# Matmuls on zeros where TensorE waits, and another order of the first unit, the second attention and the last routing, in a two-layer gated cross-attention network

**Trace summary.** One profiled execution on the slowest core, in us unless ns is written; L12 is line 12 of the kernel. 1 busy time (PEld: TensorE's weight loads), 2 busy tenths in 40 slices (PEclk: granted clock), 3 DMA queues, 4 the chain that ended last, 5 costly groups with the idle time before them and its releaser, 6 DMA issues.

```text
span 300.2 us, 7061 instructions
## 1 busy us (share of the span) xinstructions
PE 256.6 (85%) x2872; PEld 215.3 (72%) x2872; DVE 190.8 (64%) x476; ACT 109.9 (37%) x187; POOL 70.5 (23%) x83
## 2 busy tenths in 40 slices
PE   0769989999999999899999899457987869488794
PEld 0648777788898887699999799336776657466673
DVE  1455898975539889943667744746598652666643
ACT  3355545456234553412344343061542342111210
POOL 2346382655326324200102200300220100111000
PEclk9999999999999999999999999756799577799799
DMA  7409500300000016985950033003400000000101
GB/s 224 126 10 303 174 3 3 125 19 3 2 0 3 2 22 81 115 293 190 161 121 2 0 107 105 1 0 118 96 2 2 2 2 2 0 1 0 37 2 35
DMA packets 13712, 18.72 MB, mean 62 GB/s; under 512 B 2280, under 2 KB 9832, under 8 KB 13552
## 3 DMA queue, kind: packets, MB, share of 16 engines
q1 hardware_dynamic: 13536, 18.01, 23.9%
q10 hardware_dynamic: 144, 0.26, 0.4%
HBM read 13.55 MB, written 4.72 MB: 61 GB/s over the span
## 4 chain that ended last, share of the span: by engine, by line
PE 66%; DVE 17%; issue 9%; POOL 4%; ACT 2%; DMA 1%; POOLq 0%; DVEq 0%
PE OC L1090 8%; PE MB L951 5%; PE SP L1011 5%; PE MB L1050 5%; PE TP L1020 4%; PE OC L1033 4%; PE MB L953 4%; PE MB L952 4%; DVE NM L819 3%; PE MB L1161 3%; PE MB L1165 2%; PE TP L1202 2%; PE OC L1039 2%; DVE S_sb L674 2%; PE SP L951 2%
## 5 line engine op out<-in xcount | busy, mean ns | idle before, releaser
L388 POOL TENSOR_TENSOR S_sb<-S_sb,nmax 128x512 f32<-128x512 f32 x32 | 33.2, 1039 | 39.9 <-DVE nmax L683 39.9
L775 DVE SCALAR_TENSOR_TENSOR x_sb<-OC,gate,x_sb 128x128 f32<-128x128 f32 x64 | 18.0, 344 | 26.7 <-PE OC L1090 26.6
L1090 PEld LDWEIGHTS OC<-f_w,hid 128*128 128x128 f32 x256 | 30.9, 191 | 1.3
L1090 PE MATMUL OC<-f_w,hid 128*128 128x128 f32 x256 | 31.0, 275 | 0.0
L674 DVE TENSOR_TENSOR S_sb<-SP,maskb 128x512 f32<-128x512 f32 x32 | 21.9, 685 | 12.7 <-PE SP L1011 12.6
L683 DVE TENSOR_REDUCE nmax<-S_sb 128x4 f32<-128x512 f32 x32 | 22.0, 686 | 1.1
L1020 PE MATMUL TP<-id_sb,S_sb 128*128 128x128 f32 x128 | 19.5, 275 | 2.9 <-POOL S_sb L388 2.9
L497 ACT ACTIVATE PT<-TP 128x512 f32<-128x512 f32 x32 | 17.6, 597 | 6.6 <-PE TP L1020 6.6
L1020 PEld LDWEIGHTS TP<-id_sb,S_sb 128*128 128x128 f32 x128 | 15.0, 141 | 6.1 <-POOL S_sb L388 4.7
L1011 PE MATMUL SP<-arena_f 64*128 64x128 f32 x256 | 18.6, 285 | 0.8 <-ACT arena_f L473 0.8
L358 POOL TENSOR_SCALAR var_eps<-mv 128x4 f32<-128x4 f32 x8 | 1.9, 239 | 70.0 <-DVE mv L634 70.0
(11 more groups left out here) (175 smaller groups left out, 607.4 us busy)
## 6 DMA issues: line engine op xcount, KB each, us to landing
arena_f<-in_zeros SPq DMA_DIRECT2D x1, 2048.0 KB, 16.7
w_raw<-in_w SPq DMA_DIRECT2D x4, 384.0 KB, 4.0
k_dram<-f_r SPq DMA_DIRECT2D x3, 512.0 KB, 16.5
arena_r<-k_dram SPq DMA_DIRECT2D x4, 384.0 KB
arena_r<-q_dram SPq DMA_DIRECT2D x8, 192.0 KB
ew_raw<-in_f0w SPq DMA_DIRECT2D x1, 1024.0 KB, 6.4
f_w<-in_f0w SPq DMA_DIRECT2D x1, 1024.0 KB, 10.4
row_dram<-f_r SPq DMA_DIRECT2D x2, 512.0 KB, 3.1
```

The source lines that it names most:

```text
L388: g.tensor_tensor(S_sb[:, b], S_sb[:, b], nmax[:, b].unsqueeze(2).to_broadcast([P, H4, P]), ALU.add).then_inc(shifted, 1)
L775: ins = v.scalar_tensor_tensor(x_sb[:, b, :], OC[:, n % 2, batch(t)], gate0[:, b, e:e + 1], x_sb[:, b, :], ALU.mult, ALU.add)
L1090: ins = mm(OC[:, n % 2, batch(t)], hid[:, n % 2, c, batch(t)], f0_w2[:, e, c, :], start=(c == 0), stop=(c == 1))
```

**Old kernel.**

| what | value |
|---|---|
| median of 3 runs | 304.38 us (303.11 to 305.13) |
| the profiled execution, whole | 302.32 us |
| its span | 300.2 us |
| busy, PE | 256.6 us (85%) |
| busy, DVE | 190.8 us (64%) |
| busy, ACT | 109.9 us (37%) |
| busy, POOL | 70.5 us (23%) |
| mean granted TensorE clock | 0.932 |

**Task.**

```python
x = x + tanh(g_xattn[0]) * attn0(norm(x), ctx)   # 16 heads of 64, causal, masked, softmax
x = x + tanh(g_ffn[0])   * moe0(norm(x))         # 8 experts (SiLU, 256 wide) and 4 zero experts, top 2
x = x + tanh(g_xattn[1]) * attn1(norm(x), ctx)   # 16 heads of 8, softmax, biases
x = x + tanh(g_ffn[1])   * moe1(norm(x))         # 8 routed (top 2) and 2 shared experts, 64 wide, gated SiLU
```

**Patch.** Five edits. (1) TensorE gets matmuls on a tile of zeros (`keep_clock`): 20 of 512 columns at the start, 24 of 256 columns ahead of the first transpose of maxima, 20 of 256 columns ahead of the transposes of the first gates. Their results are overwritten. (2) The low part of the first weights is made by DVE, in two parts, with a semaphore of its own (`w_first`), and no longer by POOL; SP's load of group 2 waits for that one. (3) The first unit's order is keys, keys, transposes, values 0, queries, queries, values 1, on TensorE, ACT and in the ring. (4) In the second attention the transpose of the maxima stands ahead of the next scores, except the first of them, which for sequence 1 comes ahead of the loop; hooks stand ahead of `outputs1`; DVE does some hooks ahead of the maxima, some between maxima and division, some behind it. (5) `hidden1(1)` and the output projection of the second half come ahead of the first gates, the routing ahead of the last division, and each step of the last layer norm and routing about one expert earlier.

```diff
-    uses = [("k", 0, 0), ("k", 0, 1), ("v", 0, 0), ("v", 0, 1), ("t", 0, 0), ("q", 0, 0), ("q", 0, 1)]
+    uses = [("k", 0, 0), ("k", 0, 1), ("t", 0, 0), ("v", 0, 0), ("q", 0, 0), ("q", 0, 1), ("v", 0, 1)]
     for u in range(UNITS):
...
     for b in range(B + 1):
-        uses += {1: [("q1", 1)], B: [("l", 1, 0)]}.get(b, [])
         if b < B:
             uses.append(("m", b))
+        uses += {0: [("t", 2, 1)], 1: [("q1", 1)], 5: [("y1", 0, 0), ("y1", 0, 1)], 7: [("t", 3, 0)],
+                 B: [("l", 1, 0)]}.get(b, [])
         if b:
             uses.append(("o", b - 1))
-        uses += {0: [("t", 2, 1)], 5: [("y1", 0, 0), ("y1", 0, 1)], 7: [("t", 3, 0)]}.get(b, [])
-    for n in range(N1):
+    uses += [("y1", 1, 0), ("y1", 1, 1), ("g", 0), ("t", 3, 1)]
+    for n in range(1, N1):
         if pair1(n) < C1 - 1:
             uses.append(("b", n))
-        uses += {0: [("y1", 1, 0), ("y1", 1, 1), ("g", 0)], 2: [("t", 3, 1)], 3: [("l", 1, 1)],
-                 4: [("g", 1)]}.get(n, [])
+        uses += {2: [("l", 1, 1)], 4: [("g", 1)]}.get(n, [])
     return uses
...
             for g in range(2, G):
-                sp.wait_ge(w_lo, 2 * (g - 1))
+                sp.wait_ge(*((w_first, 2) if g == 2 else (w_lo, 2)))
                 sp.dma_start(w0_raw[:, g % 2], w0[g]).then_inc(in_w0[g % 2], 16)
...
+            g.memset(warm_sb[:], 0.0).then_inc(warm_set, 1)
             const(neg_half[:], -0.5)
...
             rstd_of(0, 0)
-            split_w0(0, 0)
-            split_w0(0, 1)
             const(euler[:], math.e)
...
             keys0(0, 1)
+            xnT_hi_copy(0, 0)
             values0(0, 0)
-            values0(0, 1)
-            xnT_hi_copy(0, 0)
             queries0(0, 0)
             queries0(0, 1)
+            values0(0, 1)
             split_w0(1, 0)
...
                     hook()
-            hooks = {0: [lambda: xnT_hi_copy(2, 1)],
+            hooks = {0: [lambda: xnT_hi_copy(2, 1)], 1: [lambda: queries1(1)],
                      2: [lambda: split_f1(0), lambda: split_f1(1)], 3: [lambda: split_f1(2), lambda: split_f1(3)],
...
                 exp1(b, 0)
-                if b == 0:
-                    queries1(1)
                 exp1(b, 1)
-            hooks = {0: [lambda: gates_hi(0)], 2: [lambda: xnT_hi_copy(3, 1)], 4: [lambda: gates_hi(1)]}
+            hooks = {1: [lambda: gates_hi(0), lambda: xnT_hi_copy(3, 1)], 5: [lambda: gates_hi(1)]}
             for n in range(N1):
...
+            def split_w0(part):
+                sl = slice(0, 512) if part == 0 else slice(512, 768)
+                dve.wait_ge(w_hi, part + 1)
+                v.tensor_tensor(w0_lo[:, 0, sl], w0_raw[:, 0, sl], w0_hi[:, 0, sl].bitcast(F32), ALU.subtract
+                                ).then_inc(w_first, 1)
...
             statistics(0, 0)
+            split_w0(0)
             split_ctx(0)
             normed(0, 0)
+            split_w0(1)
             xnT_lo_copy(0, 0)
...
             max1(0, 0)
+            max1(0, 1)
             normed(2, 1)
-            max1(0, 1)
-            hooks = {5: [lambda: residual(1, 0, 0), lambda: residual(1, 0, 1), lambda: stats_after(3, 0)],
-                     6: [lambda: normed(3, 0)], 7: [lambda: xnT_lo_copy(3, 0)]}
+            early = {1: [lambda: queries1(1)], 7: [lambda: xnT_lo_copy(3, 0)]}
+            mid = {0: [lambda: xnT_lo_copy(2, 1)], 5: [lambda: residual(1, 0, 0), lambda: residual(1, 0, 1)]}
+            late = {5: [lambda: stats_after(3, 0)], 6: [lambda: normed(3, 0)]}
             for b in range(B):
                 shift1(b)
-                if b == 0:
-                    xnT_lo_copy(2, 1)
+                for hook in early.get(b, ()):
+                    hook()
                 if b + 1 < B:
                     max1(b + 1, 0)
-                    if b == 0:
-                        queries1(1)
                     max1(b + 1, 1)
+                for hook in mid.get(b, ()):
+                    hook()
                 if b:
                     normalise1(b - 1)
-                for hook in hooks.get(b, ()):
-                    hook()
+                for hook in late.get(b, ()):
+                    hook()
+            route_best(1, 0)
             normalise1(B - 1)
-            route_best(1, 0)
-            hooks = {0: [lambda: residual(1, 1, 0), lambda: residual(1, 1, 1), lambda: route_gates(1, 0), lambda: gates_lo(0),
-                         lambda: stats_after(3, 1)],
-                     1: [lambda: normed(3, 1)], 2: [lambda: xnT_lo_copy(3, 1)],
-                     3: [lambda: route_best(1, 1), lambda: route_gates(1, 1)], 4: [lambda: gates_lo(1)],
+            residual(1, 1, 0)
+            residual(1, 1, 1)
+            stats_after(3, 1)
+            route_gates(1, 0)
+            hooks = {0: [lambda: normed(3, 1), lambda: gates_lo(0)], 1: [lambda: xnT_lo_copy(3, 1)],
+                     2: [lambda: route_best(1, 1)], 3: [lambda: route_gates(1, 1)], 4: [lambda: gates_lo(1)],
                      5: [lambda: finish(0, 0), lambda: finish(0, 1)]}
...
+            def keep_clock(dst, times):
+                for _ in range(times):
+                    mm(dst, warm_sb[:, 0:P], warm_sb[:, 0:dst.shape[-1]], start=True, stop=True)
...
-            def weights0(s):
-                if s < G:
-                    pe.wait_ge(w_lo, 2 * s + 1)
+            def weights0(s, part):
+                if s == 0:
+                    pe.wait_ge(w_first, part + 1)
+                elif s < G:
+                    pe.wait_ge(w_lo, 2 * s + part - 1)
...
                 bank = take(name)
-                weights0(s)
+                weights0(s, 0)
                 if g == 0:
...
                 bank = take(name)
-                if s < G:
-                    pe.wait_ge(w_lo, 2 * s + 2)
+                weights0(s, 1)
                 for b in range(2):
...
                 bank = take(name)
+                if b == 0:
+                    keep_clock(bank[:, 256:512], 24)
                 pe.wait_ge(maxed1, 2 * (b + 1))
...
             def outputs1(b):
-                name = ("o", b)
-                bank = take(name)
+                bank = take(("o", b))
                 pe.wait_ge(expd1, 2 * (b + 1))
...
                 bank = take(name)
+                if h == 0:
+                    keep_clock(bank[:, 256:512], 20)
                 pe.wait_ge(gated[1], h + 1)
...
+            pe.wait_ge(warm_set, 1)
+            keep_clock(SP[:, 0, :], 20)
             keys0(0, 0)
             keys0(0, 1)
+            xn_transposes(0, 0)
             values0(0, 0)
-            values0(0, 1)
-            xn_transposes(0, 0)
             queries0(0, 0)
             queries0(0, 1)
+            values0(0, 1)
             hooks = {4: [lambda: xn_transposes(0, 1)], 12: [lambda: xn_transposes(1, 0)], 13: [lambda: logits(0, 0)],
...
                 expert0(n)
-            hooks = {0: [lambda: xn_transposes(2, 1)], 5: [lambda: output1(0, 0), lambda: output1(0, 1)],
-                     7: [lambda: xn_transposes(3, 0)]}
+            hooks = {0: [lambda: xn_transposes(2, 1)], 1: [lambda: queries1(1)],
+                     5: [lambda: output1(0, 0), lambda: output1(0, 1)], 7: [lambda: xn_transposes(3, 0)]}
             scores1(0, 0)
             scores1(0, 1)
+            scores1(1, 0)
             for b in range(B):
-                if b == 1:
-                    queries1(1)
+                maxima1(b)
                 if b + 1 < B:
-                    scores1(b + 1, 0)
+                    if b:
+                        scores1(b + 1, 0)
                     scores1(b + 1, 1)
-                maxima1(b)
+                for hook in hooks.get(b, ()):
+                    hook()
                 if b:
                     outputs1(b - 1)
-                for hook in hooks.get(b, ()):
-                    hook()
                 turned1(b, 0)
...
             outputs1(B - 1)
-            hooks = {0: [lambda: output1(1, 0), lambda: output1(1, 1), lambda: gates_turn(0)],
-                     2: [lambda: xn_transposes(3, 1)], 3: [lambda: logits(1, 1)], 4: [lambda: gates_turn(1)]}
-            for n in range(N1):
-                if pair1(n) < C1 - 1 and n > 1:
+            hidden1(1)
+            output1(1, 0)
+            output1(1, 1)
+            gates_turn(0)
+            expert1(0)
+            xn_transposes(3, 1)
+            for n in range(1, N1):
+                if pair1(n) < C1 - 1:
                     spread_gates(n)
+                if n == 2:
+                    logits(1, 1)
                 if n + 1 < N1:
                     hidden1(n + 1)
-                if n == 1:
-                    spread_gates(n)
-                for hook in hooks.get(n, ()):
-                    hook()
+                if n == 4:
+                    gates_turn(1)
                 expert1(n)
...
```

More of the change, by code:

```diff
@@ L108, in build @@
         maskb = sb("maskb", [P, B, P], BF16)
+        warm_sb = sb("warm_sb", [P, 512], BF16)
         row_of = sb("row_of", [P, 2, 32])
@@ L214, in build @@
```

(4 more changed lines are left out.)

**Forecast.** TensorE bounds it (66% of the chain of waits), with slack at the start, second attention and last routing. Terms -4.2, -3.4, -4.1, -2.4, -5.7 and +2.7 sum to -17.1: 302.3 to 285.2, on the median 287.3; range 281.5 to 294.5.

**Effect.** Change in run time: -5.9%.

The changed kernel takes 287.19 us (median of 4 runs, 284.83 to 293.3) against 304.75 for the kernel before in 4 runs: a ratio of 0.9408, 95% interval 0.9309 to 0.9506. The forecast was 287.3. The profiled execution took 284.83 us, the fastest of the four; that of before took 302.32, under all four of its runs.

The account below looks back on a forecast made before the run.

Parts of the forecast that it names:

- Term 1: Start, up to POOL's first shift: zero products lift the clock, new order; -4.2 us, bounds -2.0 and -4.8.
- Term 2: Second attention to shift 5: first sequences earlier, then scores 4 wait for queries from memory; -3.4 us, bounds -5.4 and 0.
- Term 3: Shift 5 to end of values 7: 20.8 us plus 1.7 for one low stretch, against 26.6; -4.1.
- 4, to expert 1: End of values 7 to end of expert 1: half 0's routing ahead of last division; -2.4 us, bounds -0.7 and -3.
- 5, to expert 5: Expert 1 to expert 5: logits one step earlier, gates ahead of their need; -5.7 us, bounds -3.5 and -6.
- deductions: Added back: one clock fall at an unnamed place +1.7, ten hand-overs at 0.1 +1.0; +2.7 us.
- the first of the two cases: At the start: clock rises 4.3 us after the first zero product; the 20 take 6.6 us, ending at 7.7.
- rival B: Second attention: set by queries' way through memory; scores 4 at 215, Term 2 0, second low stretch; 292.4, chance 0.20.
- a warm sequence gains nothing: Second attention: at full clock other chains are as long as the shortened one; 4.62 us before, 4.7 taken.
- rival D: From 213 to the end: new order keeps TensorE's clock low; 310 us on the median; chance 0.03.
- A (clock stays up): Wherever products or the new order bridge a gap, the clock stays up: -22.5, 281.9 us; chance 0.15.
- C: Products of zeros don't hold the clock: Term 1 -2.0, 1 more at the gates; 290.5 us; chance 0.10.

Follow-up runs that it names:

- number 1: The changed kernel without any product of zeros, orders kept: 289.57 us, ratio 0.9504 to the kernel before.
- 2: The kernel before, in its old order, with all 64 products of zeros and the POOL memset added: 304.72 us, ratio 0.9967.
- number 9: The changed kernel, second half's queries read back from the first half's place in memory, so computed but unused by its attention: 282.52 us, ratio 0.9255.
- number 8: The changed kernel with the second queries made earlier, between the two halves of the turned scores of sequence 0: 282.96 us, ratio 0.9317.
- number 10: The changed kernel with 32 more products of zeros ahead of scores 4, where TensorE waits for the queries: 283.92 us, ratio 0.9303.
- number 3: The changed kernel without the 24 products ahead of the first transpose of the maxima: 290.13 us, ratio 0.9409.
- number 12: The kernel of number 8 without the 24 products and the 20 at the gates, only the start's products kept: 289.02 us, ratio 0.9455.
- number 4: The changed kernel without the 20 products ahead of the first gates: 285.45 us, ratio 0.9366.
- number 7: The kernel before with only the new order of the tail, from the last division on, no products: 299.83 us, ratio 0.9868.
- 6: The kernel before with only the new order of the second attention, no products: 299.82 us, ratio 0.9888.
- 11: The kernel of number 8 (second queries earlier) with 18 products of zeros ahead of scores 4: 283.71 us, ratio 0.9267.

**Why the prediction was right.**

The forecast time was met within 0.1 us on the median and 0.4 on the profiled execution. The first is luck, as the four runs spread over 8.5 us. The terms were less exact than the sum; their errors cancel in part.

| Term | forecast | measured |
|---|---|---|
| 1, start | -4.2 | -3.3 (189.24 to 185.93) |
| 2, to shift 5 | -3.4 | -1.2 (37.45 to 36.28) |
| 3, to the end of values 7 | -4.1 | -5.3 (26.63 to 21.34) |
| 4, to expert 1 | -2.4 | -2.5 (13.41 to 10.92) |
| 5, to expert 5 | -5.7 | -5.1 (18.11 to 13.04) |
| deductions and the rest | +2.7 | -0.2 |
| sum | -17.1 | -17.5 |

(The terms are rounded each by itself.)

**Term 1** was right in mechanism. The products took 6.46 us for a forecast of 6.6 and the clock rose where the first of the two cases had it. Scores came 0.5 us late; POOL's rstd took 1.59, 0.55 more than its 1.04 before. Of the 4.3 gained at the scores 3.7 was left at POOL's first shift and 3.3 at the end of the mixture. Numbers 1 and 2 split it: 1.9 us of the 3.3 come from the order and DVE's part (187.38 against 189.24), 1.6 from the products alone (187.63), which makes 3.5 for 3.3 measured together.

**Term 2** held the step that was mis-sized most. "Scores 4 need the second queries back from memory" and "11.6 us" was the right mechanism, and it decided the stage: TensorE waited 3.64 us there, the clock fell, and of 9.8 us gained at shift 3 only 4.5 were left at shift 5 (7.9 in number 9, without the wait). But scores 4 came at 211.06 + 3.3 = 214.4 on the clock of before, not 212.3. Of the 2.1 late, 0.9 are the way: 12.5 from q_lo's end in the place of 11.6. (Over eight traces it is 11.3 to 12.8, so a part of the 0.9 is this execution's.) The 11.6 were counted until the queues were quiet, and that held: their share is 0.74 in the window up to 210 and 0.01 behind it, 11.5 after q_lo's end. What I left out is the step from the last packets to the first use, 1.1 us here (210 to 211.06); in the kernel before it can't be seen, as TensorE was busy until its scores 4. The other 1.1 is q_lo, which ended at 198.53 + 3.3 = 201.8 and not at the 200.8 that I had chosen. That was my value for the full clock; the clock had fallen near 193, in spite of the 24 products, and my value for the low one was 201.5. So rival B's price for scores 4 (215) was nearly right. What it foresaw behind them, a second low stretch, wasn't there: term 3 gained more, not less. Numbers 8, 9 and 10 show the mechanism from three sides. Queries 1.9 earlier: scores 4 2.9 earlier, stage 2 2.1 shorter. No way through memory: no wait, stage 2 3.6 shorter. Products in the gap: scores 4 where they were, at 211.07. A fourth side is the clock ahead of scores 4: from the end of the first mixture they come after 25.13 us in the changed kernel (granted clock 0.78), 25.15 in number 3 (0.66) and 25.09 in number 10 (0.93). TensorE's clock makes no difference to them. Nor does the fall of the clock in the wait, which I priced in shifts 4 and 5, show over the whole stage: number 9 has no such wait and takes as long behind scores 4 (32.40 and 32.49).

**That a warm sequence gains nothing** held: from shift 4 to shift 5 it takes 4.96 us at the full clock, 4.62 before. The new order's gain lies in the first sequences, as argued: shift 1 at 194.03 + 3.3 = 197.3 on the clock of before, for a forecast of 197.65. The 24 products ended at 189.37, beside DVE's maxima and 0.17 us ahead of the transpose, which waited for DVE; they cost nothing.

**Term 3** came out 1.2 better, and in part by luck. Shift 6 came after 7.8 us (7.9 forecast), shift 7 after 13.6 (13.2), the end of values 7 after 21.3 (20.8, and 1.7 for a low stretch). A low stretch of 3.4 us was there, but not behind the idle time ahead of the transposes: TensorE waits 1.41 us there, up to 236.07, and the clock stays. It lies at 230.6 to 234, in the sequence ahead of that, and cost some 0.5 us, not 1.7.

**The price of a low clock.** A low microsecond was put at half of itself, in term 3, in the deductions and in rival D. The rows give less. In this table stage 2 is cut at the start of scores 4; lengths in us, with the mean granted clock g:

| | up to scores 4 | g | behind | g |
|---|---|---|---|---|
| changed kernel | 25.13 | 0.78 | 32.49 | 0.86 |
| number 3 | 25.15 | 0.66 | 35.86 | 0.76 |
| number 10 | 25.09 | 0.93 | 34.33 | 0.80 |
| number 9 | 21.64 | 0.76 | 32.40 | 0.89 |
| number 8 | 21.87 | 0.84 | 33.64 | 0.85 |
| number 12 | 23.50 | 0.70 | 36.47 | 0.68 |

(1 - g) x 2 x length is the low time. Ahead of scores 4 it costs nothing in the first three, as memory sets them. Behind them it is 9.1 us in the changed kernel, 17.2 in number 3 and 13.7 in number 10, which are 3.4 and 1.8 us longer: 0.4 for each low microsecond. Numbers 8 and 12 have 10.1 and 23.3 and are 2.8 apart, 0.2. DVE, ACT and the hand-overs between them don't slow down with TensorE: one of DVE's maxima takes 1.22 at either level. Stage 3 gives 0.3 to 0.4: 24.90 at 0.93 in number 4, 25.13 at 0.93 in number 1 and 26.90 at 0.87 in number 7, against 23.96 at 1.00. These are single executions, so the prices are rough. By 0.2 to 0.4, rival D's 34 more low us would cost some 7 to 14, an estimate from these rows, and not 17: even so the change would have been faster than before.

**Terms 4 and 5** were right to 0.1 and 0.6. The 20 products ended at 248.5, ahead of the gates at 248.96. What they give can't be told: stage 3 takes 24.90 and 25.13 without them (numbers 4 and 1, clock 0.93) and 23.96 with them, but 23.94 without them in number 12, and the whole of number 4 has no larger ratio than the change.

**The deductions** (2.7) show nowhere by themselves; they are inside the measured terms. Terms 1, 2 and 5 gave 3.7 less than forecast, terms 3 and 4 gave 1.3 more, and the 2.4 between them were covered by the 2.7 set aside. So the sum is nearer than the working deserves.

**Readings and signs.** Two readings of mine were loose. TensorE is not over nine tenths busy in all slices from the fifth to the twenty-fifth, three show 8; and 0.7 + 0.92 + 1.02 + 1.95 is 4.6, not 4.65. Of the signs, scores of unit 0 (14.38), the experts and shift 1 came as set down for a right forecast. The gap ahead of scores 4 ended 12.5 us behind q_lo and not 11 to 12, and of the clock line's slices 29 to 32, which low throughout would have meant wrong, three are low (7, 7, 6, 9).

**Rivals.** A (clock stays up) didn't come: the clock line has its dip. C didn't come either: products of zeros do lift the clock at the start (first keys 0.23 apart with them, 0.43 in number 1). Whether they hold it over a gap isn't shown. They carry little: the change without them has 0.9504, with them 0.9408, intervals overlapping. (The 0.9967 of the products alone says less, as two groups stood in the way there.) Most of the gain is the orders'. **The rule weighed** (the Trainium skill, TensorE: Matmul & The Clock Gate, HAM oscillation — how this bites in real kernels), that idle gaps between bursts cost the clock, agrees with the changed kernel's fall near 210 and number 12's near 209.5, each in the wait for the queries. It doesn't agree as the only cause with the fall near 203.3, behind 91 and 84% of busy time, nor with that near 230.6, behind 100 and 84%. Number 9, which has no such wait, falls too (0.50 from 204 to 206). And number 12, busy for 19.9 of 20 us, stays at 1.2 GHz.

**What stays open.** The three orders alone give 3.5% and together with the products 5.9%. In the single traces of numbers 6 and 7 the stage that wasn't touched took longer at a lower clock, by 1.9 and 2.5 us, while single runs of the kernel before, 301.52 and 305.41 beside them, lie 3.9 apart themselves. So where the missing 2.4% go, and what sets the moment of a fall, no run here tells. Nor is it settled whether 8 is better than the change: 0.9229 to 0.9404 overlaps 0.9309 to 0.9506. Of the versions that compute the whole, 8, 10 and 11 had the lowest medians (282.96, 283.92, 283.71); I would take 8, the simplest of them.

**What to carry to other kernels.**

When a change pulls the first steps of a stage forward, look for the transfer that was hidden behind them: here the wait for it took back some 3.5 of 9.8 us (shift 5 at 222.21, and at 218.75 without it), and moving its source 1.9 us ahead took 2.1 us off the stage in its trace, while products of zeros in the gap left the transfer where it was. Price a low clock by the chain that it stands in, not by TensorE's work: here it cost nothing ahead of the step that a transfer set, and 0.2 to 0.4 of the low time elsewhere. And measure the parts together too: alone they showed 3.5% of 5.9.

**What the runs showed that I had not expected.**

The clock can fall and stay low with TensorE at work: the changed kernel's falls near 230.6 behind 2 us of full work and 2 us with 1.67 busy, and number 12 has 20 us at 0.50 with 19.9 of them busy. Bridging the wait settled nothing: with a bridge (10) and without (3) the clock fell near 211.8, and where a bridge closed the wait and the clock held (11), the stage was no shorter.

Writing q_hi and q_lo (128 x 512 each) to memory and reading them back cost 11.3 to 12.8 us from the end of q_lo to the first use in eight traces (numbers 1, 3, 4, 6, 8, 10 and 12 and the changed kernel). In the changed kernel the two landings alone are 4.40 and 5.56 us of it, and the rest is SP's issuing one behind the other; in six of the others the first landing took 3.05 to 3.35.

DVE's four xn of 128 x 128 took 2.61 us beside POOL's subtraction of 512 columns and 1.14 in the same place once that subtraction had gone to DVE, which does its 512 columns in 0.69 (from 6.63, ahead of xn). Taking work from POOL and giving it to DVE shortened DVE's own path to xn, 2.61 against 0.69 + 1.14, though 0.42 more for the second part follows (from 9.31) and POOL's rstd beside DVE's subtraction took 0.55 longer.
